# Attention probabilities turned by VectorE in 32x32 blocks and two DRAM transfers, instead of by TensorE transposes

### What is the reference?

```python
q = _rope((x @ wq).reshape(B, S, 32, 128), pos)
k = _rope((x @ wk).reshape(B, S, 8, 128), pos)
v = (x @ wv).reshape(B, S, 8, 128)
qg = q.reshape(B, S, 8, 4, 128)
scores = jnp.einsum('bqhgd,bshd->bhgqs', qg, k) * 128 ** -0.5
allowed = (j <= i) & (j > i - 128)
attn = jax.nn.softmax(jnp.where(allowed, scores, neg), axis=-1)
out = jnp.einsum('bhgqs,bshd->bqhgd', attn, v).reshape(B, S, 4096)
return out @ wo
```

### Which lines change?

Four transposes on TensorE per block and the copies from PSUM behind them are replaced. VectorE scales the probabilities in PSUM in place, then turns them in 32x32 blocks into `probs`; the Sync queue writes `probs` (256 KB) to a tensor in DRAM, waits until it has landed, and reads it back in another order into `p_keys`; ScalarE and VectorE take the hi and lo halves of `pT` from there. So that the transfers move long runs, keys are kept in a permuted order (the K rotation writes them so, and the masks and the folded scores are read through rearranged views). The transposes remain for the very first block and the last step. To make room in SBUF, `v_diff` is gone: the difference of the values is made in PSUM in place, so VectorE makes `vd_lo` ahead of the scaling and only then frees that PSUM bank. GpSimd's `place_probs` moves behind the second rotation's lo half.

```diff
+        def spread_keys(mask):
+            return mask.rearrange("p (j b) -> p b j", b=QB).unsqueeze(1).to_broadcast([P, GQ, QB, 32])
...
+        p_keys = sb("p_keys", [P, GQ * P])
...
+        bounce = nc.dram_tensor("bounce", (QB, 32, QB, P), F32, kind="Internal").ap()
+        probs = sb("probs", [P, GQ * P])
...
+        def spread(tile):
+            return tile.rearrange("p (t b j) -> p t j b", b=QB, j=32)
+        def rotated(i, par):
+            return rot[par].rearrange("p (t j b) -> p t j b", b=QB, j=32) if PROJ[i] == "K" else rot[par][:, :]
+        def by_heads(tile):
+            return tile.rearrange("p (a h i) -> p h a i", a=QB, h=GQ)
+        def heads(tile):
+            return tile.rearrange("p (h a i) -> p h a i", a=QB, h=GQ)
...
+                def move_keys(k):
+                    sp.wait_ge(probs_ready, k + 1)
+                    sp.dma_start(bounce.rearrange("a j b n -> (a j) (b n)"), probs[:, :]).then_inc(keys_out, 16)
+                    sp.wait_ge(keys_out, k * 16)
+                    sp.dma_start(p_keys[:, :].rearrange("p (a n) -> p a n", a=QB), bounce.rearrange("a j b n -> (j b) a n")).then_inc(keys_moved, 16)
...
-                            if r < QB - 1:
+                            if idle and r < QB - 1:
                                 turn_probs(k + 1)
...
-                            if r == QB - 1 and not idle:
-                                turn_probs(k + 1)
...
-                def probs_hi(k):
+                def probs_hi(k, turns=None, moved=None):
                     act.wait_ge(pv_done, k)
-                    act.wait_ge(turned, k + 1)
-                    nc.scalar.copy(pT[0][:, 0, :], p_t[:, 0, :]).then_inc(pt_hi, 1)
+                    if turns is None:
+                        act.wait_ge(*moved)
+                        nc.scalar.copy(heads(pT[0][:, 0, :]), by_heads(p_keys[:, :])).then_inc(pt_hi, 1)
...
-                def normalise_probs(k):
+                def normalise_probs(k, turn=True):
                     dve.wait_ge(exped, k * GQ + GQ)
                     nc.vector.reciprocal(rinv[:, :], rsum[:, :]).then_inc(rinv_ready, 1)
                     dve.wait_ge(rinv_ready, k + 1)
-                    nc.vector.tensor_tensor(probs[:, :, :], p_s[:, :, 0:P], rinv[:, :].unsqueeze(2).to_broadcast([P, GQ, P]),
-                                            ALU.mult).then_inc(probs_ready, 1)
...
+                    nc.vector.tensor_tensor(p_s[:, :, 0:P], p_s[:, :, 0:P], scale, ALU.mult).then_inc(probs_scaled, 1)
+                    dve.wait_ge(probs_scaled, k)
+                    dve.wait_ge(pt_hi, k)
+                    nc.vector.transpose(probs.rearrange("p (b h j) -> p b h j", b=QB, h=GQ),
+                                        p_s[:, :, 0:P].rearrange("p h (b j) -> p b h j", b=QB)).then_inc(probs_ready, 1)
+                def probs_lo(k, turn=True):
                     dve.wait_ge(pt_hi, k + 1)
-                    nc.vector.tensor_tensor(pT[1][:, 0, :], p_t[:, 0, :], pT[0][:, 0, :].bitcast(F32), ALU.subtract).then_inc(pt_lo, 1)
+                    if turn:
+                        nc.vector.tensor_tensor(heads(pT[1][:, 0, :]), by_heads(p_keys[:, :]), heads(pT[0][:, 0, :].bitcast(F32)),
+                                                ALU.subtract).then_inc(pt_lo, 1)
...
-                            if r < QB - 1:
-                                normalise_probs(k + 1)
                             if r == 0:
                                 dve.wait_ge(vd_hi, step(G, b) + 1)
-                                nc.vector.tensor_tensor(vd[1][:, :, :], v_diff[:, :, :], vd[0][:, :, :].bitcast(F32),
+                                nc.vector.tensor_tensor(vd[1][:, :, :], natural[:, HD:QB * HD], vd[0][:, :, :].bitcast(F32),
                                                         ALU.subtract).then_inc(vd_lo, 1)
+                                dve.wait_ge(vd_lo, step(G, b) + 1)
+                                dve.sem_inc(proj_freed, 1)
+                            if r < QB - 1:
+                                normalise_probs(k + 1, not idle)
...
-                                if part == 0 and r < QB - 1 and not idle:
-                                    place_probs(slot(G, b, r + 1))
+                            if r < QB - 1 and not idle:
+                                place_probs(slot(G, b, r + 1))
```

More of the change, by code:

```diff
@@ L116, in table @@
             return tab[:, 2 * S + i * P:2 * S + (i + 1) * P]
-        causal = table(0).unsqueeze(1).to_broadcast([P, GQ, P])
-        own_keys = table(2).bitcast(U32).unsqueeze(1).to_broadcast([P, GQ, P])
+        def spread_keys(mask):
+            return mask.rearrange("p (j b) -> p b j", b=QB).unsqueeze(1).to_broadcast([P, GQ, QB, 32])
+        causal = spread_keys(table(0))
+        own_keys = spread_keys(table(2).bitcast(U32))
         ident = table(4)
@@ L134, in program @@
         vd = pair("vd", [P, QB - 1, HD])
-        v_nat, v_diff = sb("v_nat", [P, QB - 1, HD]), sb("v_diff", [P, QB - 1, HD])
+        v_nat = sb("v_nat", [P, (QB - 1) * HD])
+        p_keys = sb("p_keys", [P, GQ * P])
         wq_s = pair("wq_s", [P, KT, GQ * HD])
@@ L188, in program @@
         yo = [rot[0], rot[1], over("yo2", "v_hi", [P, D]), over("yo3", "v_lo", [P, D])]
[L189 to L194, removed]
+        small = [v_nat[:, i * QB * NE:(i + 1) * QB * NE].rearrange("p (t e) -> p t e", e=NE) for i in range(8)]
+        logits, top, eq, mix, lane = small[:5]
+        at = small[5].bitcast(U32)
+        at_f, share = small[6][:, :, 0:2], small[7][:, :, 0:2]
+        lead = v_nat[:, 8 * QB * NE:8 * QB * NE + QB]
         rings = ps("rings", [P, 2, 512])
@@ L217, in program @@
         dve_chain = sem("dve_chain")
+        probs_scaled, keys_out, keys_moved = sem("probs_scaled"), sem("keys_out"), sem("keys_moved")
         x_normed, acc_ready = sem("x_normed"), sem("acc_ready")
@@ L279, in q_or_k @@
         def q_or_k(half, parity, i):
-            return kT[half][:, :] if PROJ[i] == "K" else q2[parity][half][:, PIECE[PROJ[i]], :]
+            return spread(kT[half][:, :]) if PROJ[i] == "K" else q2[parity][half][:, PIECE[PROJ[i]], :]
+        def spread(tile):
[6 more added lines that the diff above has]
+            return tile.rearrange("p (h a i) -> p h a i", a=QB, h=GQ)
         def keys_before(r):
@@ L343, in _, with loads @@
                     reload_x(b)
-                def group(G, half, kind):
+                def move_keys(k):
[3 more added lines that the diff above has]
+                    sp.dma_start(p_keys[:, :].rearrange("p (a n) -> p a n", a=QB), bounce.rearrange("a j b n -> (j b) a n")).then_inc(keys_moved, 16)
+                def group(G, half, kind):
+                    for b in range(PAIR):
+                        for r in range(QB):
+                            if not (kind == "last" and b == 1):
+                                move_keys(slot(G, b, r) + 1)
+                            if r == 0:
+                                loads(G, half, kind, b)
+                def loads(G, half, kind, b):
+                    if b == 1:
+                        if kind == "ln":
+                            sp.wait_ge(spare_turned, spare_at(f"L{PAIR}{KT - 1}"))
+                            reload_x(PAIR)
+                        elif kind == "last":
+                            sp.wait_ge(proj_ready, ring_at(G, 0, "V") + 1)
+                            for row in (0, P // 2):
+                                sp.dma_start(b_base_in[row:row + 1, :], b_base.unsqueeze(0)).then_inc(b2_loaded, 16)
+                        return
                     sp.wait_ge(w_split, G * PIECES + QKV_PIECES)
@@ L352, in group @@
                         sp.dma_start(r_nat, w_router).then_inc(w2_loaded, 16)
-                        sp.wait_ge(proj_ready, ring_at(G, 0, "V") + 1)
-                        for row in (0, P // 2):
-                            sp.dma_start(b_base_in[row:row + 1, :], b_base.unsqueeze(0)).then_inc(b2_loaded, 16)
                         return
+                    if kind == "first1":
+                        sp.wait_ge(spare_turned, spare_at(f"L{B - 1}{KT - 1}"))
+                        reload_x(B - 1)
                     g = 0 if kind == "ln" else G + (1 - HKV * half)
@@ L362, in group @@
                     load_wo(g)
[L363 to L366, removed]
                 groups(sp, group)
@@ L471, in turn_probs @@
                     for h in range(GQ):
-                        mm = pe.transpose(p_t[:, 0, h * P:(h + 1) * P], probs[:, h, :], ident)
+                        mm = pe.transpose(p_t[:, 0, h * P:(h + 1) * P], probs[:, h * P:(h + 1) * P], ident)
                     mm.then_inc(turned, 1)
@@ L728, in swap_halves, with rope_to_hi @@
                     nc.scalar.copy(swap[par][64:128, :], src[0:64, :]).then_inc(swapped, 1)
-                def rope_to_hi(j, par, dst):
+                def rope_to_hi(j, i, par, parity):
                     act.wait_ge(rope_sum, j + 1)
```

(78 more changed lines are left out.)

1 line of the change is left out of this document (removed).

### Where does the old version spend its time?

The page is one execution under the profiler, slowest core; times in us unless marked ns, Lnnn a source line. Parts: engine busy times, 40 slices in busy tenths (PEclk is TensorE's granted clock), DMA queues, the critical chain, the costliest instruction groups (busy, mean ns, idle before and its releaser), DMA issues.

```text
span 1480.4 us, 22542 instructions
## 1 busy us (share of the span) xinstructions
PE 1433.7 (97%) x7364; PEld 1186.9 (80%) x7364; DVE 1057.1 (71%) x1770; ACT 801.3 (54%) x2120; POOL 740.0 (50%) x646
## 2 busy tenths in 40 slices
PE   6899999999999999999999999999999999988998
PEld 4688888888888887778888888888888888877787
DVE  6777677667776768877777776777676677876764
ACT  3555555655555555466555555555555555555441
POOL 4554645555455545456555654555555645543021
PEclk9999999999999999999999999999999999999999
DMA  9401010101001010100201010100101010100011
GB/s 351 159 1 43 30 43 28 43 28 43 28 0 43 28 43 30 43 30 29 80 21 44 29 44 29 43 28 18 52 0 43 28 43 29 44 1 1 1 57 57
DMA packets 48696, 64.16 MB, mean 43 GB/s; under 512 B 5742, under 2 KB 22254, under 8 KB 48636
## 3 DMA queue, kind: packets, MB, share of 16 engines
q1 hardware_dynamic: 48636, 63.41, 13.2%
HBM read 59.21 MB, written 4.19 MB: 43 GB/s over the span
## 4 chain that ended last, share of the span: by engine, by line
PE 71%; DVE 9%; ACT 7%; issue 6%; POOL 6%; DMA 1%; SPq 0%; DVEq 0%; POOLq 0%; ACTq 0%
PE rings L434 26%; PE p_w L644 18%; PE p_s L441 11%; PE p_o L620 5%; POOL kT_lo L1392 3%; PE p_o L629 3%; PE p_t L472 3%; ACT p_s L741 3%; POOL swap L1388 2%; DVE nmax L1052 1%; ACT swap L728 1%; DVE p_s L1050 1%; ACT swap L727 1%; PE rings L585 1%; PE rings L566 1%
## 5 line engine op out<-in xcount | busy, mean ns | idle before, releaser
L434 PE MATMUL rings<-hT,wq_s_hi 128*128 128x512 f32 x1024 | 324.8, 394 | 1.8 <-issue 1.0
L1388 POOL TENSOR_TENSOR swap<-swap,tab 128x512 f32<-128x512 f32 x129 | 167.2, 1296 | 259.6 <-ACT swap L728 259.6
L741 ACT ACTIVATE p_s<-p_s,nmax 128x128 f32<-128x128 f32 x512 | 174.5, 341 | 170.5 <-DVE nmax L1052 170.4
L1041 DVE TENSOR_TENSOR rot<-rot,swap 128x512 f32<-128x512 f32 x160 | 182.7, 1142 | 62.5 <-POOL swap L1388 56.8
L434 PEld LDWEIGHTS rings<-hT,wq_s_hi 128*128 128x128 f32 x1024 | 188.3, 189 | 37.6 <-DVE rot L1036 1.6
L644 PE MATMUL p_w<-wo_s_hi,oT_hi 128*128 128x512 f32 x512 | 213.3, 417 | 3.4 <-DVE oT_lo L1193 1.6
L644 PE MATMUL p_w<-wo_s_hi,oT_lo 128*128 128x512 f32 x512 | 202.4, 395 | 0.0
L644 PE MATMUL p_w<-wo_s_lo,oT_hi 128*128 128x512 f32 x512 | 201.3, 393 | 0.0
L434 PE MATMUL rings<-hT,wq_s_lo 128*128 128x512 f32 x512 | 200.4, 392 | 0.0
L732 ACT CAST q_hi<-rot 128x512 fp32r<-128x512 f32 x128 | 79.6, 622 | 197.3 <-DVE rot L1041 196.6
L1036 DVE TENSOR_TENSOR rot<-rings,tab 128x512 f32<-128x512 f32 x160 | 110.5, 691 | 65.8 <-ACT swap L728 63.9
(11 more groups left out here) (226 smaller groups left out, 3219.2 us busy)
## 6 DMA issues: line engine op xcount, KB each, us to landing
wq_in<-in_L_attn_wq SPq DMA_DIRECT2D x16, 1024.0 KB, 5.5
wo_in<-in_L_attn_wo SPq DMA_DIRECT2D x16, 1024.0 KB, 5.1
acc<-in_L_attn_x SPq DMA_DIRECT2D x8, 1024.0 KB, 7.9
wm<-in_L_wmod SPq DMA_DIRECT2D x6, 1024.0 KB, 13.7
wk_in<-in_L_attn_wk SPq DMA_DIRECT2D x16, 256.0 KB, 5.8
wv_in<-in_L_attn_wv SPq DMA_DIRECT2D x16, 256.0 KB, 6.1
out<-rot SPq DMA_DIRECT2D x8, 256.0 KB, 2.0
out<-yo SPq DMA_DIRECT2D x8, 256.0 KB, 2.0
```

Of the source, the lines that this page charges most:

```text
L434: mm = pe.matmul(dst[:, :], lhs, hT[b_next][rhs][:, k, :], start=(at == 0), stop=(at == MM - 1))
L741: nc.scalar.activation(p_s[:, h, 0:P], p_s[:, h, 0:P], ACT.Exp, bias=nmax[:, h:h + 1], accum_out=rsum[:, h:h + 1]).then_inc(exped, 1)
L1041: nc.vector.tensor_tensor(rot[par][:, :], rot[par][:, :], swap[par][:, :], ALU.add).then_inc(rope_sum, 1)
L1388: nc.gpsimd.tensor_tensor(swap[par][:, :], swap[par][:, :], sin, ALU.mult).then_inc(sin_done, 1)
```

### How long did it take before?

| | |
|---|---|
| median of 3 runs | 1482.58 us (1482.27 to 1484.75) |
| profiled execution | 1482.14 us, span 1480.4 us |
| TensorE busy (matmuls) | 1433.7 us, 97% of the span |
| VectorE, ScalarE, GpSimd busy | 71%, 54%, 50% |
| DMA | mean 43 GB/s, 64.16 MB |
| mean granted TensorE clock | 0.994 of full speed |

### What happened to the run time?

New time over old: 1.1649, so slower.

The changed kernel takes 1725.56 us (median of 4 runs, 1723.65 to 1729.73) against 1482.42 us (4 runs): 243 us slower, ratio 1.1649 with a 95% interval of 1.1621 to 1.1676. The forecast was 1605 us, range 1520 to 1690: the direction came true, and the time lies above the range.

A forecast was written before the change was run, and what follows sets the result against it. TensorE, busy 97%, was taken as the bound. A step gains 2.4 us there and loses 6.2 us: +3.8 us, times 32 steps +122 us, giving 1605 us, range 1520 to 1690.

The forecast's parts named there:

- The loop: On VectorE, pT_lo waits for the DRAM round trip ahead of the next mask: 6.2 us lost per four-block step.
- The transfers: Per block, a 256 KB store to DRAM and its load back, with the wait between them: 4.6 us.
- the credit for TensorE: Four transposes removed per block save TensorE 0.60 us: 2.4 us per step, 77 us over 128 blocks.
- the late mask: In the block crossing between steps, VectorE's next mask starts at 646.4 instead of 643.75, about 2.7 us late.
- the block turn: VectorE's added pass turning each block's probabilities: 0.69 us, of which some 0.4 us shows in blocks where rotations fill the gap.
- The moved vd_lo: The block after the step crossing also waits for vd_lo on VectorE; that block was given another 2.7 us.
- a lower clock: Longer stalls may lower the clock, which would cost more; no size or separate chance given.

### Why the prediction had the direction right and the size wrong

**The main cause.** The kernel got 243 us slower mainly because the probabilities of 124 of its 128 blocks now wait for a 4.7 us round trip to DRAM inside VectorE's fixed order. With both transfers still made but nobody waiting for them, the kernel took 1577.4 instead of 1725.6 us: the wait, with what hangs on it, is 148 of the 243 us. The lo half of the turned probabilities waits for the second transfer; the mask of the next block stands behind it on VectorE, and everything of the next block behind that mask. In one of the blocks that have little else on VectorE there, it stood still for 3.83 us ahead of the lo half; over the kernel this standing still comes to 254 us, more than the 148 us that taking the wait away gave back.

**The loop was forecast right in its sum, and one of its blocks by luck.** The prediction said that two blocks of a step would take 2.7 us longer each from mask to mask and the other two 0.4 us each, 6.2 us per step of four blocks. One undisturbed step shows this (from the masks' start times of the two traces, us):

| block that is masked first | before | after | difference | forecast |
|---|---|---|---|---|
| second of a step | 9.87 | 12.28 | +2.4 | +2.7 |
| third | 10.77 | 11.25 | +0.5 | +0.4 |
| fourth | 12.37 | 12.96 | +0.6 | +0.4 |
| first of the next step | 8.26 | 11.02 | +2.8 | +2.7 |
| sum | 41.27 | 47.51 | +6.2 | +6.2 |

The transfers were estimated at 4.6 us and took 2.0 + 2.7 us. The median step rose by 7.0 us (41.3 to 48.3), as many steps are longer than this one.

In the block that crosses into the next step (the last row) the mechanism is the one forecast: its median was 8.27 us before, 11.16 us in the changed kernel, and 8.20 us with the transfers made but not waited for. In the second block it is not. The prediction gave it 2.7 us for the same wait, but its median of 12.38 us only fell to 11.58 us without the wait, against 9.89 us before: the wait is 0.8 us of its 2.5 us. There the mask then waited for TensorE's scores (2.80 us in the step that was looked at), and TensorE had waited 2.0 us for VectorE in that block. So that row is luck.

**The step that failed: the credit for TensorE.** From those 6.2 us the prediction took 2.4 us off, four times the 0.60 us of the transposes (77 us over 128 blocks, of which 124 lost them). But the 6.2 us were already the time from mask to mask of the new kernel less that of the old, and the measured four add up to 6.2 us as well: no credit is left to take off. On the path that the prediction followed for the late mask the transposes no longer stand, so what they cost there was counted already; and what TensorE saved besides became waiting, as its busy share fell from 97 to 86%. The credit was to be had only where TensorE was the bound, and that was the same step in which it was assumed not to be. Without the credit the sum would have been 32 x 6.2 = 198 us, 1681 us in all; the rest of the miss, 45 us, is steps that grew by 7.1 us on average (212 us over 30) and the late weights below.

Even by itself the credit was too large. The kernel before with the transposes simply left out took 1452.0 us, 32 us less than the kernel before beside it, not 77. First, four transposes do not always hold TensorE for the 0.60 us of their row: the next matmul can start before the row's end, in the kernel before by a median of 0.43 us after their start (one case below), and without them TensorE's busy time fell by 57.7 us (1433.7 to 1375.9).

```profile
1341.64 0.60 PE L472 MATMUL p_t<-tab,probs 128*128 128x128 f32 x4
1341.99 0.48 PE L644 MATMUL p_w<-wo_s_hi,oT_hi 128*128 128x512 f32 x1
```

Second, a TensorE that is busy 97% looked like the sole bound; but where the step has most rotations, a block took 12.37 us from mask to mask with the transposes and 12.38 us without, so there something else set the time.

**A term that was not in the sum: the queue.** In the last group the loads of the feed-forward weights stand behind a block's transfers on the Sync queue. TensorE stood still once for 21.29 us for the last of them, and the time between the last two steps' first masks grew by 25.9 us (48.5 to 74.4). The prediction put nothing for this order. No run moved the loads back, so what they cost is read from the trace alone.

**Another one: the masks' rows.** As the keys are permuted, the masks are read with a stride of four values, and the predicated copy rose from a median of 697 to 1074 ns. With the masks read in natural order the changed kernel took 1689.6 us, so this cost 36 us, which the table holds already. The prediction counted 0.7 us for the block turn (it took 0.72 us) and nothing for the masks. That its loop still came out is partly luck, as slack that it did not count made up for some of them: in the crossing block the mask took 0.37 us longer, and yet the probabilities were scaled 4.29 us after its start, against 4.28 us before.

**Was VectorE's added work the cause instead?** It is the second part. With no wait for the transfers 95 us above the kernel before are left, of which the interval with the late weights holds 25 us. Leaving the 0.72 us block turn out there as well gave 39 us back. What makes up the rest was not separated.

**The moved vd_lo** (the lo half of the difference of the values, which the change puts ahead of the scaling) was held to lengthen the second block of a step. Put back behind the scaling, the kernel took 1736.0 us, 10 us more; the PSUM bank that it frees comes later, and TensorE's wait for it rose from 9.6 to 36.9 us. And with the next mask put ahead of the lo half, which should have opened the loop, the kernel took 1777.3 us, since the lo half then stood behind a mask that waits for TensorE's scores, and TensorE's product with v waited 133.0 us for the lo half, against 41.5 us.

**The clock.** The prediction named a lower clock as a risk without a price, and it came: the mean granted clock was 0.942 against 0.994 before. Without the wait it was 0.989, and the same 6868 matmuls kept TensorE busy for 1417.8 us instead of 1488.1 us. How much of the 148 us this is was not separated.

### What carries over to other kernels?

When a change takes work off the busiest engine and puts a latency into another engine's in-order stream, write down the loop of that stream first. If it is longer than the busiest engine's period, it is the new period, and what the first engine saves must not be subtracted from it. A busy share of 97% does not say that each microsecond taken off is gained: remove the work in a trial kernel and measure. And a queue that waits for a transfer also delays every load that stands behind it.

### What was not expected of the hardware?

**A stride in a mask.** The predicated copy of 128x512 values took 1074 ns with its mask read at a stride of four 4-byte values and 689 ns with runs of 32 values, the rest being the same. The Trainium skill, "SBUF — State Buffer", section "Door 1: The DMA port swizzle (why `[64,N]` ≈ `[32,N]`)", says that SBUF gives full rate only if a 16-byte line is hit at least twice in a row; a read that goes to a new line for each value, as here, is that case, and the two runs agree with it. The remark there that fp32 can stride for free by 4, if it is meant for a step of four values, does not hold here: the measurement decides.

**Two SBUF operands on VectorE.** In the kernel before without transposes, pT_lo read from SBUF instead of PSUM rose to a median of 1115 ns, and up to 1848, from 678 ns, so that the run which reads the old PSUM bank is the cleaner one for the transposes (first the statistics of pT_lo with SBUF read, then one row each of GpSimd's and VectorE's timelines):

```profile
L1060 DVE TENSOR_TENSOR pT_lo<-probs,pT_hi x128: 677/1115/1848, 58.0 to 1373.3; 128x512 fp32r<-128x512 f32 x128
```

```profile
405.46 1.09 POOL L1394 TENSOR_SCALAR_AFFINE_SELECT pT_hi<-pT_hi 128x512 fp32r<-128x512 f32 x1
```

```profile
405.98 1.12 DVE L1060 TENSOR_TENSOR pT_lo<-probs,pT_hi 128x512 fp32r<-128x512 f32 x1
```

GpSimd's instruction (a median of 0.64 us in the kernel after) lies beside it and takes longer too. The Trainium skill, "SBUF — State Buffer", section "Who interferes with whom", says that a VectorE operation with two SBUF inputs and a GpSimd operation that reads SBUF keep each other out for a whole instruction. The longer times of both agree that they hinder each other; that one is shut out until the other ends, these rows, which overlap by 0.57 us, do not show.

**TensorE at its lower clock.** Behind three waits of 1.37, 1.56 and 0.76 us (from 443.8 to 449.5 us of the kernel after) the granted clock of TensorE was 0.54, near the lower of its two levels (1.2 of 2.4 GHz); before them it was 1.00, and 0.99 soon after. The stretches, kernel after (busy us and instructions of each engine, granted clock, DMA share, GB/s):

```profile
441.60:443.80 2.20, 2.20 (x11) 1.51 (x9) 0.00 (x0) 0.07 (x1) 0.00 (x0) 1.00 0.40 119
449.40:452.60 3.20, 3.15 (x7) 2.18 (x8) 2.76 (x5) 2.03 (x4) 2.77 (x3) 0.54 0.15 56
453.00:455.50 2.50, 2.50 (x13) 2.00 (x12) 0.69 (x1) 0.00 (x0) 0.60 (x1) 0.99 0.40 112
```

Seven matmuls fill 3.15 us in the second stretch, thirteen 2.50 us in the third. So a wait costs TensorE more than its length, and in part hides in the busy time.
